# Attention scores and small fp32 products multiplied in groups of 32 array columns

### What does this kernel compute?

```python
sh = group_norm(x, norm_g, norm_b)                          # tokens x channels
scores = einsum('bhqd,bhkd->bhqk', qh, kh) / sqrt(hd)       # 8 heads of 16, 1024 x 1024 each
standard_out = einsum('bhqk,bhkd->bhqd', softmax(scores), vh)
# a second pair of attentions with 64 channels each, on spatially gated queries
...
t = t + attn(layernorm(t), w_qkv)                           # 8 heads of 16 again
t = t + experts(layernorm(t), top 2 of 8)                   # logits, routing, two layers, biases
```

### Which lines change?

A helper `by_groups` splits a product's output rows, and with them the columns of its weights, into blocks of 32, and issues one matmul for each block with the same moving operand; only the last one signals. It replaces the whole product for the attention scores (four matmuls of 99 rows by 32 columns instead of one of 99 by 128), for the products of the projections of the convolutional block, the group norms, the spatial gate, the routing slots and the experts' second bias. Transposes, the logits, the fusion layers, the token block's projections, the experts, the maxima and the 64-channel attentions are multiplied as before.

```diff
--- before.py
+++ after.py
@@ -820,13 +820,19 @@
                                    k_even[rows, cols(k)], start=True, stop=True)
                 mm.then_inc(blocks_ready["b"], 1)
 
+            def by_groups(out, weight, src, start=True, stop=True):
+
+                for at in range(0, out.shape[0], 32):
+                    mm = pe.matmul(out[at:at + 32], weight[:, at:at + 32], src, start=start, stop=stop)
+                return mm
+
             def transposes(bank, src, count=4, rows=P):
                 for t in range(count):
                     mm = pe.transpose(ps[0:rows, bank, t * P:(t + 1) * P], src(t), w("ident"))
                 return mm
 
             def half_product(weight, src, h, m=P):
-                return pe.matmul(ps[0:m, SM, :], weight, src[:, cols(h)], start=True, stop=True)
+                return by_groups(ps[0:m, SM, :], weight, src[:, cols(h)])
 
             def small_product(name):
                 start_small(name)
@@ -844,7 +850,7 @@
                     mm = transposes(SM, lambda t: tok[:, 4 * q + t, :])
                 elif name in ("pre", "norm", "post"):
                     pe.wait_ge(done[f"{name}_stats"], 1)
-                    mm = pe.matmul(ps[:, SM, 0:2], w("group"), mv[:, 0, :], start=True, stop=True)
+                    mm = by_groups(ps[:, SM, 0:2], w("group"), mv[:, 0, :])
                 elif name in ("kA0", "kA1", "qA0", "qA1"):
                     pe.wait_ge(done["xh_a"], int(name[2]) + 1)
                     mm = half_product(w("w" + name[0]), xh, int(name[2]))
@@ -852,8 +858,8 @@
                     h = int(name[2])
                     for t in range(4):
                         tt = 4 * h + t
-                        mm = pe.matmul(ps[:, SM, t * P:(t + 1) * P], xh[:, tt * P:(tt + 1) * P],
-                                       w("wv" if name[1] == "A" else "wvm"), start=True, stop=True)
+                        mm = by_groups(ps[:, SM, t * P:(t + 1) * P], xh[:, tt * P:(tt + 1) * P],
+                                       w("wv" if name[1] == "A" else "wvm"))
                 elif name in ("c10", "c11"):
                     pe.wait_ge(done["x1"], 1)
                     mm = half_product(sa1w[:, :], x1, int(name[2]), 96)
@@ -868,8 +874,7 @@
                     pe.wait_ge(done["conv2"], 1)
                     for j in range(2):
                         q = 2 * int(name[2]) + j
-                        mm = pe.matmul(ps[:, SM, 2 * P * j:2 * P * (j + 1)], sa3w[quarter(q), :], conv2[quarter(q), :],
-                                       start=True, stop=True)
+                        mm = by_groups(ps[:, SM, 2 * P * j:2 * P * (j + 1)], sa3w[quarter(q), :], conv2[quarter(q), :])
                         if j == 0:
                             mm.then_inc(done["c3_first"], 1)
                             pe.wait_ge(done["c3_first"], 1 + int(name[2]))
@@ -897,11 +902,11 @@
                     mm = transposes(SM, lambda t: gate[:, 4 * h + t, :], rows=NE)
                 elif name == "slots":
                     pe.wait_ge(done["routes"], 1)
-                    pe.matmul(ps[:, SM, 0:NT * NE], below[:, :], both[:, 4:NT + 4, :].rearrange("p t e -> p (t e)"),
-                              start=True, stop=False)
-                    pe.matmul(ps[:, SM, 0:NT * NE], w("ones"), run_a[:, 4:NT + 4, :].rearrange("p t e -> p (t e)"),
-                              start=False, stop=True)
-                    mm = pe.matmul(ps[:, SM, NT * NE:(NT + 1) * NE], w("ones"), run_a[:, NT + 3, :], start=True, stop=True)
+                    by_groups(ps[:, SM, 0:NT * NE], below[:, :], both[:, 4:NT + 4, :].rearrange("p t e -> p (t e)"),
+                              stop=False)
+                    by_groups(ps[:, SM, 0:NT * NE], w("ones"), run_a[:, 4:NT + 4, :].rearrange("p t e -> p (t e)"),
+                              start=False)
+                    mm = by_groups(ps[:, SM, NT * NE:(NT + 1) * NE], w("ones"), run_a[:, NT + 3, :])
                 elif name.startswith("tg"):
                     g = int(name[2:])
                     pe.wait_ge(rows_loaded[g % 2], 16 * (g // 2 + 1))
@@ -915,8 +920,7 @@
                     pe.wait_ge(small_free, small[f"trg{h}"])
                     for t in range(4):
                         tt = 4 * h + t
-                        mm = pe.matmul(ps[:, SM, t * P:(t + 1) * P], low[:, tt * P:(tt + 1) * P], b2w[:, :],
-                                       start=True, stop=True)
+                        mm = by_groups(ps[:, SM, t * P:(t + 1) * P], low[:, tt * P:(tt + 1) * P], b2w[:, :])
                 elif name == "ff1":
                     for q in range(2):
                         bank = ps[:, pair_bank(q), :]
@@ -960,8 +964,8 @@
                 elif a == 1 and h == 0:
 
                     pe.wait_ge(mexp_done, STEPS)
-                pe.matmul(ps[:, SC + h % 2, :], ks[:, slot_of(a, g), h, t * P:(t + 1) * P],
-                          qs[:, slot_of(a, g), q, h, :], start=True, stop=True).then_inc(scores_ready[a], 1)
+                by_groups(ps[:, SC + h % 2, :], ks[:, slot_of(a, g), h, t * P:(t + 1) * P],
+                          qs[:, slot_of(a, g), q, h, :]).then_inc(scores_ready[a], 1)
 
             def weigh_values(a, n):
                 g, t = n // STEPS, n % NT
```

### What did one profiled run look like?

The page is one execution under the profiler, slowest core; times in us unless marked ns, Lnnn a source line. Parts: engine busy times, 40 slices in busy tenths (PEclk is TensorE's granted clock), DMA queues, the critical chain, the costliest instruction groups (busy, mean ns, idle before and its releaser), DMA issues. The chain is left out here.

```text
span 2967.0 us, 42350 instructions
## 1 busy us (share of the span) xinstructions
PE 2556.4 (86%) x15061; PEld 1024.6 (35%) x15061; DVE 2079.6 (70%) x3120; ACT 1768.8 (60%) x3510; POOL 660.0 (22%) x611
## 2 busy tenths in 40 slices
PE   3796789988999899998899889998899989998844
PEld 1122122362225422262223622254222722245234
DVE  4756878578875878668795788758786687947520
ACT  1562577557665577556675576655775576755713
POOL 4000032006120240203320151202402042202123
PEclk9997899999999999999999999999999999999967
DMA  4002230272114530164202730145301642037034
GB/s 115 3 1 46 39 53 12 82 196 63 26 50 132 123 72 1 58 191 87 42 15 91 187 70 15 58 134 113 72 1 58 199 85 36 16 101 180 11 105 135
DMA packets 171978, 228.25 MB, mean 77 GB/s; under 512 B 29680, under 2 KB 101520, under 8 KB 171664
## 3 DMA queue, kind: packets, MB, share of 16 engines
q1 hardware_dynamic: 163600, 208.90, 28.4%
q0 software_dynamic: 8192, 16.79, 2.0%
HBM read 173.39 MB, written 51.31 MB: 76 GB/s over the span
## 5 line engine op out<-in xcount | busy, mean ns | idle before, releaser
L1440 DVE TENSOR_REDUCE blockmax<-ps 128x2 f32<-128x1024 f32 x1152 | 1354.3, 1220 | 290.4 <-PE ps L786 220.8
L1249 ACT ACTIVATE prob<-ps 128x512 f32<-128x512 f32 x2048 | 1113.5, 597 | 543.5 <-PE ps L963 535.5
L963 PE MATMUL ps<-qs,ks 99*128 99x512 bf16 x2048 | 662.2, 394 | 54.3 <-ACT prob L1249 17.6
L963 PEld LDWEIGHTS ps<-qs,ks 99*128 99x128 bf16 x2048 | 176.0, 98 | 671.1 <-ACT prob L1249 583.9
L623 POOL TENSOR_TENSOR rs<-vn,vec 128x1 f32<-128x1 f32 (+1 forms) x40 | 40.2, 1005 | 1484.7 <-DVE vn L1385 1057.6
L1299 ACT ACTIVATE prob<-ps,b1t 128x128 f32<-128x128 f32 x736 | 209.8, 368 | 167.6 <-PE ps L1079 167.6
L979 PE MATMUL ps<-prob,va_b 128*32 128x512 f32 x1984 | 278.1, 634 | 1.9 <-ACT oatt L1241 1.9
L979 PE MATMUL ps<-prob,va_a 128*32 128x512 f32 x2048 | 275.4, 610 | 1.7 <-ACT oatt L1241 1.7
L1277 ACT ACTIVATE prob<-ps 128x1024 f32<-128x1024 f32 x128 | 130.1, 1024 | 160.0 <-PE ps L1036 92.5
L674 POOL DMA_INDIRECT x_dram<-ta,slot_u x128 | 124.5, 973 | 301.0 <-DVE slot_u L1660 264.4
L634 POOL DMA_INDIRECT routed<-y_dram,slot_u x128 | 126.8, 990 | 132.8 <-DMA y_dram<-prob 96.0
(11 more groups left out here) (247 smaller groups left out, 3205.8 us busy)
## 6 DMA issues: line engine op xcount, KB each, us to landing
parts_dram<-parts SPq DMA_DIRECT2D x32, 768.0 KB, 5.1
ks<-parts_dram SPq DMA_DIRECT2D x192, 128.0 KB, 4.2
qs<-parts_dram SPq DMA_DIRECT2D x384, 64.0 KB, 4.4
shared<-in_w SPq DMA_DIRECT2D x96, 256.0 KB, 3.3
prob<-in_w SPq DMA_DIRECT2D x96, 256.0 KB, 3.2
routed<-in_w SPq DMA_DIRECT2D x80, 256.0 KB, 3.5
xe<-in_w SPq DMA_DIRECT2D x48, 256.0 KB, 3.4
oatt<-in_w SPq DMA_DIRECT2D x48, 256.0 KB, 3.3
```

The costliest lines, as they stand in the source:

```text
L963: pe.matmul(ps[:, SC + h % 2, :], ks[:, slot_of(a, g), h, t * P:(t + 1) * P], qs[:, slot_of(a, g), q, h, :], start=True, stop=True).then_i ...
L1249: act.activation(prob[:, n % 3, h, :], ps[:, SC + h % 2, :], ACT.Exp, scale=HD ** -0.5).then_inc(exp_done[a], 1)
L1440: dve.tensor_reduce(cells, banks, AX.X, ALU.max).then_inc(blocks_used[f], 1)
```

### How fast was the old version?

| | before |
|---|---|
| median of 3 runs | 2971.68 us (2964.34 to 2975.74) |
| profiled execution, its own time and span | 2968.78 us, span 2967.0 us |
| PE busy | 2556.4 us, 86% of the span, 15061 records |
| PEld busy | 1024.6 us, 35%, 15061 records |
| DVE busy | 2079.6 us, 70% |
| ACT busy | 1768.8 us, 60% |
| mean granted TensorE clock | 0.958 of full speed |

### Did it help?

Run time went down by 1.1%.

| | before | after |
|---|---|---|
| median of 4 runs | 2970.55 us (2964.34 to 2975.74) | 2935.55 us (2932.79 to 2938.83) |
| ratio, 95% interval | | 0.9885 (0.9873 to 0.9897) |
| span of the profiled execution | 2967.0 us | 2936.1 us |
| instructions | 42350 | 58798 |

The change makes the kernel faster by 1.15%, 35 us between the medians. 2906 us had been forecast: the direction holds and the time lies in the range, at about half (0.53) of the forecast saving of 66 us.

What follows compares the result with a forecast made beforehand. TensorE and VectorE were both taken to bound the attention steps, VectorE being the fuller. 60% of 102 us plus about 5 us from small products gave 2972 - 66 = 2906 us, range 2850 to 2980.

Steps and rivals of the forecast that it cites:

- Step 1: In the 512 attention steps, scores in the values' shape remove two 0.10 us losses, 0.20 us a step, 102 us.
- Step 2: In the attention scores, four groups of 32 columns should cost about what one whole product does, 0.22 us.
- The rival: Scores and small products: TensorE fed no faster than 0.069 us a record, giving 3015 us; slower by over 0.5%, chance 0.20.
- Step 3: In the attention steps, 60% of the 102 us was counted, since VectorE is the fuller engine there.
- Step 4: Small products in groups: about even, with some microseconds won by the wide ones, about 5 us counted.

### Why was the prediction right in its direction, and about twice too large?

**The main cause of the measured outcome.** The kernel became 35 us faster because the scores, the values and now also many of the small products around them use TensorE in one shape, groups of 32 columns, and TensorE loses about 0.1 us at each change between groups and whole products that was read in the traces. A step of an attention is two scores, the values of the step before, two scores and then maxima and small products. From the second score of a step over the values to the third, the time fell from 1.307 to 1.078 us, 113.5 us over 496 steps. That needs the values' own shape: with the scores in groups of 64 columns the same stretch stayed at 1.309 us. And it needs the small products too: with the scores alone in groups the kernel took 2965.57 us against 2969.52, with the small products alone 2969.93, with both 2935.55 against 2970.55.

The Trainium skill, in "TensorEngine Tiling (Array Packing)", section "Tiling Modes", says that changing the tiling mode, and not just the tile, drains TensorE. The traces agree that the change of shape costs time: scores to values 0.54 to 0.45 us, values to scores 1.00 to 0.86, and a 512-column projection to the next score 0.96 us with equal whole shapes, 1.06 with unequal, 0.88 with equal groups.

**Step 1, the loss at two changes of shape, 0.20 us a step, 102 us in all: right.** It measured 0.23 us and 113.5 us.

**Step 2, four groups cost what one whole product does: right.** Two scores, now eight records instead of two, still last 0.61 us. The rival, that TensorE cannot be fed faster than 0.069 us a record, fell: the 128-column projections in groups run at 0.037 us a record.

**Step 3, 60% of the 102 us reaches the end because VectorE is the fuller engine: mis-sized, and for an incomplete reason.** In the attention steps 42.5 of 113.5 us remained, 37%, and 31% (29.4 of 94.7) in those at full granted clock in both traces. VectorE does hold steps back: with its maxima over a quarter of the columns the change saves 50 us instead of 35, and in the steps at full clock 55% remain (57.0 of 104.0) instead of 31%. But two other takers were missing from the sum. One is ScalarE: the fourth score needs the bank that the second exponential frees, so of 0.23 us saved ahead only 0.10 reaches it where the first two scores stand together (1.752 to 1.649 us from first to fourth); the stretch between third and fourth score grew by 36.7 us. The other is the changed boundary behind transposes. There the shape did not change as long as the scores were whole; now it does, and a score that began 0.49 us after four transposes begins 0.58 us after them. The 171 steps that end in a small product which the change leaves as it was, mostly transposes, saved 40.9 us at the values and kept 2.9.

**Step 4, the small products about even, some 5 us: missed as a term of the sum.** Alone they are worth nothing, as said. But they cannot be counted alone: once the scores are in groups, the 151 steps with these products cost 12.9 us more than before if the products stay whole, and 12.7 us less if they are grouped too. From a 512-column projection to the score behind it the time falls from 1.06 to 0.88 us: 0.10 is the boundary made equal again, 0.08 is the product itself, which is quicker in groups. The prediction counted the boundaries between scores and values and left out those between scores and small products. Without this part the saving would have been about 4 us, so that the time fell clearly at all hangs on a part that had been put at some 5 us: the right direction was in part luck.

**What stays open.** The profiled execution lost 11.6 us outside the attention steps. That goes with the granted clock: the eight stretches outside the steps in which a lower granted clock withheld at least 1 us more after the change took 12.9 us longer, all others together 1.3 us less. The largest, between the last image's first attention and its second, ran at 0.96 after the change and 1.00 before, and took 126.6 us instead of 122.4. Why the clock was lower there is not shown. How the saving divides between VectorE, ScalarE and the boundaries is known from single traces only.

### What carries over to other kernels?

When an operation is given another tile shape, count both sides of every neighbour: a boundary made equal paid about 0.1 us here, and a boundary made unequal cost the same, so a half-done conversion can be worth nothing. Then ask which wait stands next behind the saved time; here the wait for a PSUM bank (the memory that TensorE writes) which an exponential frees took back 37 of 113 us within the same step. Two parts of a change that touch the same boundaries have to be tried together as well as apart, because their effects don't add.

### What did the runs show of the hardware that had not been expected?

- Splitting a product of 128 output rows in four groups of 32 made a 512-column fp32 projection faster on its own: where product and score have the same shape, product start to score start went from 0.96 to 0.88 us, and where they differ from 1.06 to 1.00.
- A transpose whose records show 16 output columns behaves beside grouped scores like a whole product: the score began 0.208 us after it instead of 0.115, and behind the conv product in 16 columns 0.196 us after the last record instead of 0.312.
- Two groups of 64 columns are a little dearer than four of 32: two scores stand 0.240 us apart with the former, 0.226 with the latter and 0.220 to 0.226 whole (medians).
- The 16,448 added instructions (58798 less 42350) cost no time that shows at the scores: TensorE's idle time ahead of them is 50.3 us after and 54.3 us before.
